# Diagonals on VectorE, and two more columns of the gather as one-token DMAs

**Profile.** One profiled execution on the slowest core, in us unless ns is written; L12 is line 12 of the kernel. 1 busy time (PEld: TensorE's weight loads), 2 busy tenths in 40 slices (PEclk: granted clock), 3 DMA queues, 4 the chain that ended last, 5 costly groups with the idle time before them and its releaser, 6 DMA issues. The chain is left out here.

```text
span 10303.4 us, 197712 instructions
## 1 busy us (share of the span) xinstructions
PE 7915.8 (77%) x39808; PEld 6187.9 (60%) x39808; DVE 5659.3 (55%) x35406; ACT 5407.2 (52%) x16589; POOL 7649.7 (74%) x8019
## 2 busy tenths in 40 slices
PE   5777777777777777777777777777777877877777
PEld 3555666666656656666566565665666665665665
DVE  5545555555556455555564564555555655655542
ACT  3555555555555555555555555555555555555553
POOL 5777777777777777777777777777777777777772
PEclk7888888888888888888888888888888888888887
DMA  3333333333333333333333333333333333333331
GB/s 112 109 110 109 109 109 109 109 110 109 110 110 108 109 109 109 110 109 109 109 109 110 109 108 110 109 109 110 109 109 110 109 109 109 109 110 109 109 109 44
DMA packets 471801, 1109.75 MB, mean 108 GB/s; under 512 B 156864, under 2 KB 214208, under 8 KB 470272
## 3 DMA queue, kind: packets, MB, share of 16 engines
q0 software_dynamic: 384000, 1049.09, 35.6%
q1 hardware_dynamic: 70080, 41.12, 1.4%
q10 hardware_dynamic: 16384, 8.42, 0.3%
HBM read 1093.81 MB, written 4.19 MB: 107 GB/s over the span
## 5 line engine op out<-in xcount | busy, mean ns | idle before, releaser
L413 POOL DMA_INDIRECT ring<-table,idx_g x7400 | 7076.6, 956 | 2256.7 <-issue 2218.5
L481 PE MATMUL G<-ring,diag 128*128 128x256 f32 x16000 | 4641.5, 444 | 820.3 <-DMA ring<-table,idx_g 460.1
L481 PEld LDWEIGHTS G<-ring,diag 128*128 128x128 f32 x16000 | 3447.1, 224 | 1704.4 <-DMA ring<-table,idx_g 552.8
L796 ACT ACTIVATE diag<-ident,w_g 128x128 f32<-128x128 f32 x8192 | 2585.9, 390 | 1226.1 <-PE G L481 992.8
L1115 DVE SCALAR_TENSOR_TENSOR junk<-iota,posf,ci 128x54 f32<-128x54 f32 x7680 | 1561.6, 270 | 11.3
L413 POOL DMA_INDIRECT ring<-table,idx_l x576 | 544.9, 946 | 175.4 <-issue 151.1
L1115 DVE DVE_READ_ACCUMULATOR junk<-iota,posf,ci 128x1 f32 x7680 | 609.4, 79 | 0.0
L1032 DVE FIND_INDEX8 topi<-top,sims 128x8 uint32<-128x128 f32 x2048 | 554.4, 281 | 0.0
L446 PE MATMUL C<-ident,catt 128*128 128x128 f32 x1024 | 213.1, 345 | 412.4 <-ACT catt L836 239.9
L829 ACT ACTIVATE catt<-catt,cnm 128x128 f32<-128x128 f32 x1024 | 395.8, 388 | 185.9 <-DVE cnm L1198 166.6
L1029 DVE MAX8 top<-sims 128x8 f32<-128x128 f32 x2048 | 483.6, 276 | 12.3 <-ACT sims L742 9.9
(11 more groups left out here) (255 smaller groups left out, 11642.5 us busy)
## 6 DMA issues: line engine op xcount, KB each, us to landing
rows<-table SPq DMA_DIRECT2D x16384, 1.0 KB
rows<-table ACTq DMA_DIRECT2D x8192, 1.0 KB
ring<-table,idx_g POOLq DMA_INDIRECT x7400
ring<-table,idx_l POOLq DMA_INDIRECT x576
params_sb<-params SPq DMA_DIRECT2D x1, 6010.0 KB, 17.3
ax<-x SPq DMA_DIRECT2D x64, 64.0 KB, 2.6
aadj<-adj SPq DMA_DIRECT2D x64, 64.0 KB
cadj<-adj SPq DMA_DIRECT2D x64, 64.0 KB
```

What stands on the lines that cost most here:

```text
L413: pool.indirect_dma_start(out=m.ring[:, n % RING, k, :], out_offset=None, in_=dram["table"], in_offset=bass.IndirectOffsetOnAxis(ap=column ...
L481: last = pe.matmul(m.G0[:, 0:ROW], m.diag[:, groups_before(h, r) % DIAGS, k, :], m.rows[:, at, :] if by_row else m.ring[:, n % RING, k, :] ...
L796: last = act.activation(m.diag[:, before % DIAGS, k, :], m.ident[:, :], ACT.Copy, scale=m.w_g[:, at:at + 1])
```

**Timings so far.**

| what | before |
|---|---|
| time, median of 3 runs | 10304.36 us (10302.87 to 10307.19) |
| profiled execution | 10305.18 us, span 10303.4 us |
| TensorE busy, granted clock | 7915.8 us (77%), 0.848 |
| VectorE busy | 5659.3 us (55%) |
| ScalarE busy | 5407.2 us (52%) |
| GpSimd busy | 7649.7 us (74%) |
| share of the DMA engines' time | GpSimd's queue 35.6%, SyncE's and ScalarE's rows 1.7% together |

**Reference program.**

```python
x = x + gnn0(layernorm(x), adj)                      # B, T, D = 64, 128, 128
x = x + ffn0(layernorm(x))                           # below
x = x + gnn1(layernorm(x), adj)
x = x + ffn1(layernorm(x))

def ffn0(x, Wq_pk, pk_keys, Wq, keys_table, values_table, Wo):   # 8 heads
    q = (x @ Wq).reshape(b, n, HEADS, DIM) * DIM ** (-0.5)
    kv_scores, indices = _pk(x, Wq_pk, pk_keys)      # top 16 of 128 twice, top 16 of the sums, softmax
    ind = indices + offsets[None, None, :, None]
    k = jnp.einsum('bnhk,bnhkd->bnhd', kv_scores, keys_table[ind])
    v = jnp.einsum('bnhk,bnhkd->bnhd', kv_scores, values_table[ind])
    sim = jnp.einsum('bihd,bjhd->bhij', q, k)
    attn = jax.nn.softmax(jnp.where(causal, sim, neg), axis=-1)
    return jnp.einsum('bhij,bjhd->bhid', attn, v).transpose(0, 2, 1, 3).reshape(b, n, HEADS * DIM) @ Wo
```

**Patch.** Five columns in place of three are fetched row by row, so GpSimd fetches 123. ScalarE issues 288 one-token DMAs (9 parts of 32 rows, the first 32 ahead of slot 0, then five per slot from slot 1), SyncE 352 (11 parts, with the store of the result after the tenth). The row indices are made in the last slot of the turn before, and the rows are summed first in a turn. The diagonals are made by VectorE, four at a time in one product of the weights with an identity kept in a PSUM bank. That bank was one of the two for the key scores: these now come in four rounds through one bank, and VectorE picks the first eight from PSUM and writes the rest to SBUF, in place of ScalarE's copies. VectorE also takes ScalarE's copies of the queries and keys of stage c. Four groups are left for the next turn in place of three, and one table load of ScalarE per turn is dropped.

```diff
 GROUPS = TOPK // GROUP
+BY_ROW = 5
+RING_COLUMNS = HEADS * TOPK - BY_ROW
 RING = 8
 G_LAG = 3
 SLOTS = 2 * HEADS * GROUPS
 EARLY = 6
-CARRIED = 3
+CARRIED = 4
+BY_RING = -(-RING_COLUMNS // GROUP) - (HEADS * GROUPS - CARRIED)
 IN_TURN = HEADS * GROUPS - CARRIED
 DIAGS, DIAG_AHEAD = 4, 6
 JUNK = 4
 FOLD_KEYS, FOLD = 6, 14
 FINAL, FINAL_SLOTS = 36, 5
 VECTOR_HEADS = ()
-BY_ROW = 3
-ACT_FIRST, ACT_ROWS = 8, 4
 LOAD = 32
+PARTS = 128 // LOAD
+ACT_PARTS, ACT_PROLOGUE, ACT_FIRST, ACT_ROWS = 9, 32, 1, 5
+STORE_AFTER = 9
+ROW_SLOT = 58
 ROW_BYTES = 4 * ROW
+SIM_SLOTS = (9, 16, 21, 26)
+DIAG_SLOT = 2
+TOP_SLOT, TOP_STEP = 13, 5
 
...
+def ring_columns(n):
+
+    return max(0, min(GROUP, RING_COLUMNS - n * GROUP))
+
...
 
     for_name = lambda name: ctx.enter_context(nc.psum_tensor(name, [128, 512], F32))
-    m.A0, m.A1, m.G0 = for_name("A0"), for_name("A1"), for_name("G0")
+    m.A0, m.E0, m.G0 = for_name("A0"), for_name("E0"), for_name("G0")
...
-                    m.row_idx[column:column + 1, tokens], engines=[mybir.EngineType.SP],
-                    min_val=0, max_val=(HEADS * NK_HEAD - 1) * ROW_BYTES, skip_runtime_bounds_check_because="two key numbers and a head number")
-                for j, at in enumerate(found):
-                    token = part * LOAD + j
+            def fetch_rows(part):
+
+                column, first = part // PARTS, part % PARTS * LOAD
+                loads, found = nc.values_load_multi_w_load_instructions(
+                    m.row_idx[column:column + 1, first:first + LOAD], engines=[mybir.EngineType.SP],
+                    min_val=0, max_val=(HEADS * NK_HEAD - 1) * ROW_BYTES,
+                    skip_runtime_bounds_check_because="two key numbers and a head number")
+                loads[-1].then_inc(s["row_loaded"], 1)
+                for token, at in enumerate(found, first):
                     sp.dma_start(m.rows[token:token + 1, column, :].bitcast(U8),
                                  dram["table_bytes"][:, bass.ds(at, ROW_BYTES)])\
...
-                for column in range(1, BY_ROW):
-                    for part in range(128 // LOAD):
-                        fetch_rows(column, part)
-            if do_d:
+            def store():
                 sp.wait_ge(s["d_out"], 1)
                 sp.dma_start(dram["out"][d], m.dout[:, :]).then_inc(s["d_stored"], 16)
+
+            if do_g:
+                if do_c:
+                    sp.wait_ge(s["row_used"], 1)
+                for part in range(ACT_PARTS, BY_ROW * PARTS):
+                    fetch_rows(part)
+                    if do_d and part - ACT_PARTS == STORE_AFTER:
+                        store()
+                sp.wait_ge(s["row_in"], 16 * LOAD * (BY_ROW * PARTS - ACT_PARTS))
+            elif do_d:
...
-                sp.wait_ge(s["row_in"], 16 * 128 * (BY_ROW - 1))
 
         @block.gpsimd
         def _(pool):
...
                     pool.indirect_dma_start(
                         out=m.ring[:, n % RING, k, :], out_offset=None, in_=dram["table"],
                         in_offset=bass.IndirectOffsetOnAxis(ap=columns[:, k:k + 1], axis=0),
@@ -423,14 +440,14 @@
             if not do_g:
                 return
             pool.wait_ge(s["hand_idx"], 1)
-            for n in range(EARLY if finish else 0, HEADS * GROUPS):
+            for n in range(EARLY if finish else 0, IN_TURN + BY_RING):
                 h, r = divmod(n, GROUPS)
                 if n >= RING:
 
                     before = h - RING // GROUPS
                     used = s["g_vec_used"] if before in VECTOR_HEADS else s["g_pe_used"]
                     pool.wait_ge(used, groups_before(before, r) + 1)
-                elif n >= RING - CARRIED and do_c:
+                elif RING - CARRIED <= n < RING - CARRIED + BY_RING and do_c:
 
                     pool.wait_ge(s["g_carried"], n - (RING - CARRIED) + 1)
                 if n == IN_TURN:
...
-                if 9 <= slot < 13:
-
-                    k = slot - 9
+                if slot in SIM_SLOTS:
+
+                    k = SIM_SLOTS.index(slot)
                     if fold and k == 0:
                         pe.wait_ge(s["fold_keys"], 1)
                     pe.wait_ge(s["a_h2T"], 1)
-                    if k >= 2:
-                        pe.wait_ge(s["a_sims"], k - 1)
-                    pe.matmul((m.A1, m.A0)[k % 2][:, :], m.hand_a[:, 1, :], m.wsim[:, 512 * k:512 * (k + 1)],
+                    if k > 0:
+                        pe.wait_ge(s["a_sims"], k)
+                    pe.matmul(m.A0[:, :], m.hand_a[:, 1, :], m.wsim[:, 512 * k:512 * (k + 1)],
                               start=True, stop=True).then_inc(s["a_sim_ps"], 1)
+                if slot == ROW_SLOT:
+                    pe.wait_ge(s["a_wdiff"], 1)
+                    transpose(m.A0[0:BY_ROW, 0:128], m.chosen[:, HEADS - 1, TOPK - BY_ROW:], 128)\
+                        .then_inc(s["row_ps"], 1)
 
             def sum_group(h, r, n):
 
-                for k in range(GROUP):
-                    at = k - (GROUP - BY_ROW)
-                    by_row = n == HEADS * GROUPS - 1 and at >= 0
+                opens = r == 0 and h != HEADS - 1
+                closes = r == (GROUPS - 2 if h == HEADS - 1 else GROUPS - 1)
+                for k in range(ring_columns(n)):
                     last = pe.matmul(m.G0[:, 0:ROW], m.diag[:, groups_before(h, r) % DIAGS, k, :],
-                                     m.rows[:, at, :] if by_row else m.ring[:, n % RING, k, :],
-                                     start=(r == 0 and k == 0), stop=(r == GROUPS - 1 and k == GROUP - 1))
...
                     last.then_inc(s["d_f_ps"], 1)
 
-            if do_g:
-                transpose(m.A0[0:BY_ROW, 0:128], m.chosen[:, HEADS - 1, TOPK - BY_ROW:], 128)\
-                    .then_inc(s["row_ps"], 1)
+            def sum_rows():
+                for column in range(BY_ROW):
+                    group, k = divmod(RING_COLUMNS + column, GROUP)
+                    last = pe.matmul(m.G0[:, 0:ROW], m.diag[:, group % DIAGS, k, :],
+                                     m.rows[:, column, :], start=(column == 0), stop=False)
+                last.then_inc(s["row_used"], 1)
+
             if do_c:
-
-                for n in range(IN_TURN, HEADS * GROUPS):
+                sum_rows()
+
+                for n in range(IN_TURN, IN_TURN + BY_RING):
                     pe.wait_ge(s["gathered"][n % RING], gathered_by(c, n))
                     sum_group(HEADS - 1, n % GROUPS, n).then_inc(s["g_carried"], 1)
             def fold_keys():
...
-                    copy(m.sims[:, 4 * k:4 * k + 4, :], heads4((m.A1, m.A0)[k % 2])).then_inc(s["a_sims"], 1)
                 if slot == FINAL + HEADS // 2 * FINAL_SLOTS + 1:
                     act.wait_ge(s["a_wdiff"], 1)
                     act.activation(m.fin[:, :, :], m.fin[:, :, :], ACT.Exp).then_inc(s["a_wexp"], 1)
 
-            def diagonals(slot):
...
-                h, r = divmod(n, GROUPS)
-                before = groups_before(h, r)
-                if before == 0:
-                    act.wait_ge(s["hand_w"], 1)
-                if before >= DIAGS:
-                    act.wait_ge(s["g_pe_used"], before - DIAGS + 1)
-                for k in range(GROUP):
-                    at = h * TOPK + r * GROUP + k
-                    last = act.activation(m.diag[:, before % DIAGS, k, :], m.ident[:, :], ACT.Copy,
-                                          scale=m.w_g[:, at:at + 1])
-                last.then_inc(s["g_diag"], 1)
...
-                    act.dma_start(m.rows[token:token + 1, 0, :].bitcast(U8),
-                                  dram["table_bytes"][:, bass.ds(found[token % LOAD], ROW_BYTES)])\
+            def fetch_rows(first, count):
+
+                for i in range(first, min(first + count, ACT_PARTS * LOAD)):
+                    column, token = divmod(i, 128)
+                    if i % LOAD == 0:
+                        loads, found[:] = nc.values_load_multi_w_load_instructions(
+                            m.row_idx[column:column + 1, token:token + LOAD], engines=[mybir.EngineType.Activation],
+                            min_val=0, max_val=(HEADS * NK_HEAD - 1) * ROW_BYTES,
+                            skip_runtime_bounds_check_because="two key numbers and a head number")
+                        loads[-1].then_inc(s["row_loaded"], 1)
+                    act.dma_start(m.rows[token:token + 1, column, :].bitcast(U8),
+                                  dram["table_bytes"][:, bass.ds(found[i % LOAD], ROW_BYTES)])\
                         .then_inc(s["act_row_in"], 16)
 
             def stage_g(slot):
...
-                for first, at, ready, out in ((1, s["c_q_ps"], s["c_q"], m.cq), (3, s["c_k_ps"], s["c_k"], m.ck),
-                                              (8, s["c_pT_ps"], s["c_pT"], m.cpT), (10, s["c_o_ps"], s["c_o"], m.coT),
+                for first, at, ready, out in ((8, s["c_pT_ps"], s["c_pT"], m.cpT), (10, s["c_o_ps"], s["c_o"], m.coT),
```

(184 more changed lines are left out.)

5 lines of the change are left out of this document (removed).

**Forecast.** GpSimd's gathers were taken to bound the kernel: 128 fewer at 1.26 us save 161 us, giving 10143 us; with part of the gain lost to SyncE's late end in some turns, 10155 us, 8 times in 10 between 10130 and 10290.

**After the run.** The kernel now needs 7.2% more time.

The changed kernel took 11042.98 us (median of 4 runs, 11041.59 to 11050.24) against 10303.62 us before in the same runs (10302.85 to 10307.19): 1.0718 times as long, 95% interval 1.0702 to 1.0735, or 739.4 us more.

A forecast was written before the change was run, and what follows sets the result against it.

The forecast's parts named there:

- GpSimd's gathers set the pace: GpSimd over the turn: one gather costs 1.26 us, 125 fill 157.6 us of the 158.2 us turn, other engines wait.
- two fewer per graph give 161 us: GpSimd: two gathers taken from each of 64 graphs, 128 x 1.26 = 161 us, all on the path.
- SyncE's 352 rows take 137 us: SyncE's row issues: 0.388 us each, 352 take 137 us; without the store ahead of the last 32, done near 140.
- 12.4 us follow the store: SyncE after the store at 137.6 us: 12.4 us of rows and their landing, ending near 152 us.
- the turn ends where SyncE's last row ends: End of turn: SyncE ends near 157 us with a delayed store, holds the barrier and costs part of the gain.
- some 2 us for the landing: SyncE's end of turn: the allowance for the last rows to land after their issue, within the end near 152 us.
- the store is delayed by some 5 us, by VectorE's products: Slots ahead of the store: about eight of VectorE's 32 added products fall into busy slots, may delay it some 5 us.
- 62 us of issues: ScalarE over the turn: 160 more row issues at SyncE's price, 62 us added.
- 40 us of activations: ScalarE over the turn: 128 diagonals shed, 40 us saved.
- The way to the other side: ScalarE's five issues per slot plus VectorE's products: store 9 us later, SyncE ends about 161 us, 10475 us; slower 0.13.

**Why the prediction was wrong.**

**The main cause.** The turn no longer ends with the gathers. ScalarE issues one-token DMAs ahead of and between its own steps, 32 of them before the first, so the steps that the store of the result depends on come later: the store left 151.9 us into the turn, 14.3 us later than before. SyncE's last 32 rows stood behind the store, and the turn grew from 158.2 to 170.6 us. With the 32 rows taken from the turn's head (and all spread five per slot) the kernel took 10489.18 us, with the store put behind SyncE's rows 10720.02 us, and with both 10287.81 us, the time before the change (ratio 0.9998, 0.9988 to 1.0008) instead of 11042.98 us. TensorE's granted clock fell too, from 0.848 to 0.83, but with the store put behind SyncE's rows it was 0.848 again and 416 of the 739 us of loss were still there, so the clock isn't the cause of those.

**That GpSimd's gathers set the pace, and two fewer per graph give 161 us.** The first half was read rightly for the kernel before: with its diagonals alone moved to VectorE its gathers took 207.7 us longer in all, and the kernel 207.9 us. In the changed kernel the gathers kept their price (952 ns for 956), but once other engines end the turn, a gather saved is a longer wait: GpSimd waited 924.5 us in 62 turns for VectorE's copy of the indices. Even with both edits it waited 188.1 us, so the 161 us were never seen in the time.

**That SyncE's 352 rows take 137 us and 12.4 us follow the store.** Right: 137.1 us were measured with the store last, and 12.5 us lay between the store's end and that of the rows behind it (5302.45 - 5289.97).

**That the turn ends where SyncE's last row ends.** A term was missing. From the end of that issue to the next turn's first load 5.75 us pass in the changed kernel, for the last row to land, the barrier and the restart; the prediction had counted some 2 us for the landing and nothing for the rest, which takes 4.7 us by the trace's landings. A store 5 us late, at 142.6 us, which it took for the loss of a part of the gain, thus means 142.6 + 12.9 + 5.75 = 161.2 us, 3.0 us over the turn before: slower. With the store at its old place the same sum gives 156.2 us, so the delay of the store decides. The 5.75 us are no constant: with the 32 rows taken from the turn's head they were 7.6 us, as the last row landed 3.0 us after its issue on average, in place of 1.0.

**That the store is delayed by some 5 us, by VectorE's products.** This is the step that failed most: the delay was 14.3 us, and the largest part of it came from ScalarE. Its 62 us of issues were set against 40 us of activations as sums over the turn, but where in the turn they stand counts, as the steps behind them wait. Spread five per slot they cost nothing up to slot 25: from the first normalization to there the turn took 62.1 us, and 62.5 before. But the 32 rows at the head took 10.50 us, after which ScalarE's step in that normalization was 6.5 us late; taking them away brought the store 12.8 us forward. With VectorE's products cut to a quarter, 817 us less in all, the time fell by 80 us only.

Under the Trainium skill's page "Perfetto Trace Analysis", section "DMA Instruction — HWDGE (DVE, Sync)", the issuing sequencer is free for its next instruction only after the descriptors are generated. The trace agrees: in the 10.50 us of 32 row issues no activation starts on ScalarE.

**The way to the other side** that the prediction named, ScalarE's five issues per slot and VectorE's products delaying the store by 9 us, with a chance of 0.13 for a slower kernel, had the path right: a late store, SyncE's rows behind it, a longer turn. Of the causes of the delay it left out the 32 rows at the head, and its 10475 us were too few, since the delay was 14.3 us and the wait after the last landing was left out.

**What stays open.** The store's delay splits into 6.2 us by slot 25 (74.3 to 80.5 us into the turn) and 8.1 us after it. For the second part both ScalarE's rows and VectorE's diagonals count: without further rows from slot 21 on it shrank by 4.7 us, and the kernel before with VectorE's diagonals alone, which has fewer rows on ScalarE too, took 4.6 us more there than before. With a quarter of the diagonals' columns it shrank by 1.0 us only, so the two don't simply add, and their shares weren't measured. Nor was any run made with the key scores back in two banks, or with the copies that VectorE took over back on ScalarE.

**What held the gain back with both edits** was ScalarE again. GpSimd still waited 3 us per turn (188.1 us in 62 turns), and ScalarE's last rows, five per slot up to slot 59, landed 4.9 us ahead of the next turn, the same distance as SyncE's last row in the changed kernel (4.7). VectorE had ended 6.95 us ahead in the turn read; where it ends the turn itself the distance is 4.65 us. Ending ScalarE's rows earlier with six per slot was no way out: the kernel took 10752.98 us, as the first half of the turn grew by 7 us.

**What to carry to other kernels.**

A DMA issued from a computing engine costs its issue time in that engine's program order, so weigh it by the step that stands behind it and not by the engine's busy share. When work is taken from the engine that sets the pace, look up how much earlier the other engines reach the end of the turn, and add what lies between the last issue and the next start; in the changed kernel that was 5.75 us. A store that waits for late data goes behind the DMAs that depend on nothing.

**What the runs showed of the hardware.**

An identity read from SBUF beside weights in SBUF made GpSimd's indirect DMAs longer: 984 ns on average for 956, 207.7 us over 7400, in the kernel before with VectorE's diagonals alone. With the identity in PSUM, in the changed kernel, they took 952 ns. The trace ties it to the products: with both in SBUF, 1860 gathers beside a product (over 0.2 us of overlap) took 1080 ns on average and 5681 with none beside them 952 ns; with the identity in PSUM both kinds took 952 to 953 ns. By the Trainium skill's page "SBUF — State Buffer", section "Who interferes with whom", a VectorE instruction with two SBUF inputs contends with a GpSimd instruction that reads SBUF, while one with at most one SBUF input, outside the two-port modes, does not. The measurements agree with that, though the two kernels differ in more than the identity's place.

A batch of 32 rows holds ScalarE for 10.50 us (0.33 us a row), and between the store's issue and SyncE's next 32 rows 2.24 us pass, in which, by the code, their addresses are loaded into registers. One row more per slot on ScalarE, 288 rows in 48 slots and not in 58, cost 465 us (10752.98 for 10287.81).
